# Another order of attention stages, centring and normalisation inside the interleaved steps of a convolution and attention kernel

### What is the reference?

```python
mu, var = x.mean(axis=1), x.var(axis=1)               # over the channels of a pixel
x1 = (x - mu) * rsqrt(var + EPS) * ln_g + ln_b
x2 = silu(dw_conv3(x1))
s = dw_conv5(x2) + dw_conv7_dilated(x2) + dw_conv_1x9(x2) + dw_conv_7x1(x2)
s = s * sigmoid(x2.mean(axis=(2, 3)) @ w_gate.T)
m = einsum('oc,bchw->bohw', w_mix, s)
m = group_norm(m, 8) * gn_g + gn_b
x = x + 0.1 * (s + alpha * silu(m))
# attention over channels, 8 heads of 8 channels, N = 3136 pixels
q, k, v = std_weight(qkv_w) @ x + qkv_b
attn = softmax(l2_normalize(q) @ l2_normalize(k).T * temperature)
out = x + std_weight(proj_w) @ (attn @ v) + proj_b
```

### What does the change do?

No operation is added or removed: calls change places within each engine's program. `attention(s)` is the stage s of the attention of the pair before, `final` its output product, `skip` the gated skip of a group, `mix` the mix product of a group, `keep_mix` its copy out of PSUM; `gn_ps` is the product that averages the group statistics. In the steps, TensorE's attention products 4, 5, 8 and 9 move up, centring slots 2 and 3 move behind the last mix and behind the group-statistics product, VectorE's stages 3 to 6 stand directly behind a skip, and the sums and normalisations of slots 1, 2 and 3 change places.

```diff
 # GpSimd
                         one_root(i - 1, 1)
-                        one_root(i - 1, 2)
                         if i < PAIRS:
                             group_root(h * PAIRS + i)
+                        one_root(i - 1, 2)
 # TensorE
                     for g in range(GROUPS):
                         if front:
                             transposes(g)
-                        if back and g in (4, 5):
-                            attention(g)
+                        if back and g in (3, 4, 6):
+                            attention({3: 4, 4: 5, 6: 8}[g])
                         if front and g:
                             mix(g - 1)
-                        if g in (2, 4, 6):
+                        if g in (2, 4):
                             centre_next(g // 2 - 1)
-                        if back and g in (1, 2):
-                            attention({1: 0, 2: 2}[g])
-                    if back:
-                        attention(8)
+                        if back and g in (1, 2, 6):
+                            attention({1: 0, 2: 2, 6: 9}[g])
                     if front:
                         mix(GROUPS - 1)
+                    centre_next(2)
                     if back:
-                        attention(9)
                         final(0)
+                    if not front:
                         centre_next(3)
                     if front:
                         pe.wait_ge(gnstat, n + 1)
                         nc.tensor.matmul(gn_ps, gnavg, gst[:, 0:2], start=True, stop=True).then_inc(gn_ready, 1)
+                        centre_next(3)
 # ScalarE
-                        if back and g == 5:
+                        if front and g and g != GROUPS - 1:
+                            keep_mix(g - 1)
+                        if back and g == 4:
                             act.wait_ge(max_ready, prev + 1)
                             nc.scalar.activation(ex[:, :], lg[:, :], ACT.Tanh,
                                                  bias=sm[:, 0:1]).then_inc(tanh_ready, 1)
-                        if front and g:
-                            keep_mix(g - 1)
-                        if g in (2, 4, 6):
+                        if g in (2, 4):
                             square_next(g // 2 - 1)
                         if back and g == GROUPS - 1:
                             act.wait_ge(wpa_ready, prev + 1)
                             nc.scalar.activation(wpa[:, :], small[:, S_WPA:S_WPA + C], ACT.Copy).then_inc(wpa_kept, 1)
+                        if front and g == GROUPS - 1:
+                            keep_mix(g - 1)
                     if front:
                         keep_mix(GROUPS - 1)
+                    square_next(2)
                     square_next(3)
 # VectorE
                     for g in range(GROUPS):
-                        if back and g:
-                            attention(g)
+                        if back and g in (1, 2, 5):
+                            attention({1: 1, 2: 2, 5: 6}[g])
                         if front:
                             skip(g)
                             if g in SQ_SLOT:
                                 mix_square(SQ_SLOT[g])
+                        if back and g in (2, 3, 4):
+                            attention(g + 1)
                         if g in (3, 5):
                             normalise_next(g // 2 - 2)
                             sums_next(g // 2 - 1)
+                        if g == 6:
+                            normalise_next(1)
                     if back:
                         attention(7)
                     if front:
                         mix_square(SQ_V[-1])
-                    normalise_next(1)
-                    sums_next(2)
+                    if not front:
+                        sums_next(2)
...
                         if back:
                             keep_final(0)
-                        normalise_next(2)
+                        sums_next(2)
                         dve.wait_ge(gn_root, n + 1)
...
-                    if not front:
-                        normalise_next(2)
                     for g in range(GROUPS):
                         if back and not (front and g == 0):
                             keep_final(g)
                         if front and g >= 2:
                             skip_sum(g - 2)
                         if g == 1:
+                            normalise_next(2)
+                        if g == 2:
                             sums_next(3)
-                    normalise_next(3)
+                        if g == 5:
+                            normalise_next(3)
```

### What did one profiled run look like?

One profiled execution on the slowest core, in us unless ns is written; L12 is line 12 of the kernel. 1 busy time (PEld: TensorE's weight loads), 2 busy tenths in 40 slices (PEclk: granted clock), 3 DMA queues, 4 the chain that ended last, 5 costly groups with the idle time before them and its releaser, 6 DMA issues.

```text
span 1359.1 us, 25002 instructions
## 1 busy us (share of the span) xinstructions
PE 1218.3 (90%) x8358; PEld 724.3 (53%) x8358; DVE 921.0 (68%) x1940; ACT 582.9 (43%) x1111; POOL 131.8 (10%) x134
## 2 busy tenths in 40 slices
PE   5665999999999888989988599999999997999896
PEld 5663544544444466666665444454444455565554
DVE  4888666666666478788777666666666645767765
ACT  2332233233233566666555123323323346766762
POOL 4000000000000023333333300000000000000000
PEclk9886999999999899999999699999999998999998
DMA  9755444444444314355544374444444400233212
GB/s 162 157 115 206 136 129 122 135 132 123 131 134 112 48 28 138 121 143 143 143 96 96 107 263 129 126 132 131 125 130 134 127 23 1 96 143 142 98 48 96
DMA packets 141542, 163.07 MB, mean 120 GB/s; under 512 B 67536, under 2 KB 133328, under 8 KB 137504
## 3 DMA queue, kind: packets, MB, share of 16 engines
q1 hardware_dynamic: 140400, 161.80, 43.0%
q10 hardware_dynamic: 1072, 0.35, 0.2%
HBM read 135.94 MB, written 26.18 MB: 119 GB/s over the span
## 4 chain that ended last, share of the span: by engine, by line
issue 43%; PE 33%; DVE 19%; ACT 2%; POOL 2%; DMA 1%; DVEq 0%; POOLq 0%; ACTq 0%; SPq 0%
PE ps L638 18%; PE ps L623 3%; PE ps L616 3%; DVE zs L1100 2%; DVE xball L1298 2%; PE ps L693 2%; DVE zs L1204 2%; DVE xball L1352 2%; PE ps L784 2%; PE ps L719 2%; DVE sg L1070 2%; POOL rstd L550 2%; DVE var L1192 2%; DVE xball L1218 1%; DMA xs<-x 1%
## 5 line engine op out<-in xcount | busy, mean ns | idle before, releaser
L909 ACT ACTIVATE zs<-ps 127x448 f32 (+1 forms) x128 | 120.7, 943 | 431.1 <-PE ps L638 431.1
L638 PE MATMUL ps<-xs,tabs 128*128 128x432 f16 (+3 forms) x1344 | 251.5, 343 | 4.1 <-DVE xs L1151 3.2
L638 PE MATMUL ps<-xs,mb 128*128 128x432 f16 (+3 forms) x1344 | 249.7, 342 | 0.0
L1147 DVE CAST xs<-xs 128x448 f16<-128x448 f32 x128 | 50.4, 394 | 213.0 <-ACT xs L903 213.0
L638 PEld LDWEIGHTS ps<-xs,tabs 128*128 128x128 f16 x1344 | 126.7, 98 | 125.7 <-issue 18.5
L638 PEld LDWEIGHTS ps<-xs,mb 128*128 128x128 f16 x1344 | 126.4, 98 | 120.0 <-issue 21.4
L1131 DVE TENSOR_TENSOR xs<-zs,xs 128x448 f16<-128x448 f16 (+1 forms) x128 | 118.7, 927 | 19.4 <-DVE xs L1128 12.0
L784 PE MATMUL ps<-xball,ftb 128*128 128x448 f32 x224 | 109.6, 613 | 15.8 <-DVE ftb L1289 9.4
L1148 DVE TENSOR_REDUCE xsum<-xs 128x448 f32 (+1 forms) x128 | 115.3, 901 | 0.0
L719 PE MATMUL ps<-sg,mixT 128*128 128x448 f32 x224 | 109.6, 571 | 5.0 <-ACT sg L957 4.9
L550 POOL TENSOR_TENSOR rstd<-var,k 128x8 f32<-128x8 f32 x56 | 94.3, 1683 | 167.9 <-DVE var L1195 167.9
(11 more groups left out here) (151 smaller groups left out, 1519.8 us busy)
## 6 DMA issues: line engine op xcount, KB each, us to landing
xball<-x SPq DMA_DIRECT2D x20, 1568.0 KB, 9.3
tabs<-tabm_dram SPq DMA_DIRECT2D x64, 448.0 KB, 3.5
mb<-tabm_dram SPq DMA_DIRECT2D x64, 448.0 KB, 3.8
y<-xball SPq DMA_DIRECT2D x15, 1568.0 KB, 5.8
tabs<-tab_dram SPq DMA_DIRECT2D x64, 168.0 KB
mb<-tab_dram SPq DMA_DIRECT2D x64, 168.0 KB
xs<-x SPq DMA_DIRECT2D x8, 896.0 KB, 6.4
xs<-x SPq DMA_DIRECT2D x8, 672.0 KB, 5.4
```

What stands on the lines that cost most here:

```text
L638: mm = nc.tensor.matmul(bank[:, cols(lo, hi)], tm[j][:, a, o:o + P], x2h[:, j % 2, b, cols(lo + d, hi + d)], start=(n_ == 0), stop=(n_ == ...
L909: nc.scalar.activation(channel(c)[0:VALID, :], ps[0:VALID, 2 + j % 2, 0:COLS], ACT.Copy).then_inc(conv_kept, 1)
```

### What were the times without the change?

| | |
|---|---|
| time, median of 3 | 1360.61 us (1360.53 to 1361.75) |
| profiled execution | 1360.93 us, its span 1359.1 us |
| TensorE (PE) busy | 1218.3 us (90%) |
| VectorE (DVE) busy | 921.0 us (68%) |
| ScalarE (ACT) busy | 582.9 us (43%) |
| GpSimd (POOL) busy | 131.8 us (10%) |
| mean granted TensorE clock | 0.953 of full speed |

### What was expected?

The prediction took VectorE as nearly the limit in the first half and TensorE's order as deciding the second. First half even, second half 10 us slower: 1360.6 + 10 gives 1371 us, range 1349 to 1387.

### What happened to the run time?

The kernel now needs 1.5% more time.

The kernel became slower: 1382.79 us (median of 4, 1381.84 to 1386.23) against 1361.18 us for the kernel before on the same chip. The ratio is 1.0152, its 95% interval 1.0131 to 1.0173.

A forecast was written before the change was run, and what follows sets the result against it.

The forecast's parts named there:

- The direction: Whole kernel: chances given were slower 0.60, within 0.2% 0.11, faster 0.29; forecast time 1371 us.
- the stall in front of mix 2: Second half, TensorE: waits 0.6 us for a copy, runs the fourth-stage product 0.4 us; mix 2 starts about 1257.8, not 1256.59.
- the products in front of mixes 5 and 6: Second half, TensorE: two attention products wait ahead of mixes the group statistics need; no size of its own.
- the three terms: Second half: mix 2 stall and products before mixes 5 and 6, against softmax ahead of one skip; net 1.5 us a step.
- First half, counted as even: First half: statistics lose 0.85 us sums, norm product 1.79 us centring; against them VectorE's root and exponential waits; net nothing.
- VectorE as nearly the limit: First half: VectorE, also normalising the second half's input, is busy 26.38 us of a 33 us step, so nearly the limit.
- The way to the other side: If mixes have slack and first-half attention and norm product waits close, each step there saves about 2 us: 1347 us; faster 0.29.

### Why was the prediction wrong?

The main cause of the 21.6 us lies in the second half: TensorE runs its queue in program order, and the change put attention products that wait for VectorE in front of mix products. With TensorE's four moved attention products (stages 4, 5, 8 and 9) put back alone, a second-half step at full clock fell from 29.49 to 27.35 us, below the 27.80 us of before, its seven steps in the trace fell from 210.6 to 191.4 us, and the kernel from 1382.8 to 1370.6 us. The second cause is the first half: VectorE waits 1.16 and 0.85 us a step for two of GpSimd's roots (the inverse square roots by which it normalises the second half's input, slot by slot), which it did not wait for before. In the trace the seven steps of the second half lost 13.1 us, those of the first half 7.8 us, the rest 1.7 us.

- **The direction** was forecast as slower, 1371 us; measured 1382.8 us, +21.6 us where +10 us was expected.
- **Second half, the stall in front of mix 2** (the mix product of group 2 of a step). Forecast: the product of attention stage 4, moved in front of it, stands 0.6 us for a VectorE copy and then runs 0.4 us, so that mix 2 slips by 1.2 us and the logits with it. Measured: a stand of 0.68 us, a product of 0.49 us, a slip of 1.17 us, and with products 4 and 5 put back alone the step fell by 1.16 us. This mechanism held.
- **Second half, the products in front of mixes 5 and 6.** Named, but priced together with the rest at 1.5 us net a step. With products 8 and 9 put back alone the step fell by 0.97 us; what moved earlier on ScalarE and VectorE gives 0.45 us back, since product 8 does not wait there for the exponentials, for which it waited 1.15 us before. 1.16 + 0.97 - 0.45 = 1.68 us, measured +1.69. Seven steps make 11.8 us where 10 us were forecast, a small miss; steps with half-clock stretches add the rest of the 13.1 us. Only the stall in front of mix 2 had been worked out, so that the net of the three terms came out so near is in part luck.
- **First half, counted as even: this is the step that failed.** The forecast set 0.85 us of sums and a centring product of 1.79 us, both moved out of the way of the group statistics, against VectorE's new waits for a root and for the exponential, and called them even because VectorE's work stays the same. Measured at full clock: +1.59 us a step; in the seven steps, +7.8 us. VectorE's waits give the terms: for roots 3.3 us before and 5.3 us after, for the exponential none and 0.4 us, against 1.2 us saved on the last attention product. The credit was hardly VectorE's to have. In a step at full clock it waited only 0.56 us for the product of the group statistics, and 0.47 us after the change, so freeing TensorE of the centring gave it 0.1 us; and the sums were moved, not removed. The 1.79 us were read where the clock stood at 0.50 (610.5 to 613.9 us); at full clock that product took 1.13 us. Only in the five half-clock steps of before, where VectorE waited 1.39 us, did the move give 0.9 us; without these steps the change would have cost about 11 us, an estimate (7 x 1.59). The waits count in full: putting the normalisation of slot 1 back alone gave 1.30 us a step, that of slot 2 with its sums and root 1.13 us.
- **VectorE as nearly the limit.** The forecast took a row of 33 us for a step; that step was 37.58 us long. Its busy share, 80%, is the same in both, but in that row TensorE was busy 29.95 us, more than VectorE's 26.38, so the share did not show which engine sets the step. The runs do: the step gets shorter where one of VectorE's new waits goes, and not where TensorE's products 4 and 5 are put back (38.56 us), and a step of the changed kernel in which a half-clock stretch raised TensorE's busy time from 32.5 to 33.8 us still took 38.33 us.
- **The way to the other side** supposed that the first-half waits for the attention products and the norm product would close. The one for the last attention product (1.2 us) did close on VectorE, and stays closed with slot 1 put back; but the slot 1 normalisation that stands in front of that stage put 1.16 us of wait in its place.
- **The range** (1349 to 1387 us) held the time, though one of the two halves was forecast at nothing.

The Trainium skill, Perfetto Trace Analysis, section "Optimization Strategy", says to find the gaps between the slices of the engine that is to be sped up, and what each of them waits for. The trace agrees for the first half: the list of VectorE's waits (3.3 us for roots before, 5.3 us after; 1.2 us for the attention product before, none after) points to the loss, where the times of TensorE's products did not.

### What carries over to other kernels?

When an instruction is moved up in an in-order queue, ask when its input is ready at the new place; if it is not, everything behind it waits too, and the price is the slip of the first item behind that others need. Which engine's queue sets a step is not read from busy shares alone (here VectorE was busy 30.1 of 36.7 us and TensorE 32.7, and VectorE's waits were the ones that counted); put one wait back and see whether the step moves. Then add up that engine's own waits before and after, and take no credit for work that leaves another engine's path unless the first was waiting for it. A stage that is waiting for a slow helper (here a root of 1.64 us on GpSimd) needs other ready work between its request and its use.

### What did the runs show of the hardware?

The granted clock of TensorE takes only two levels in these traces, 0.50 and 1.00 of full speed (1.2 and 2.4 GHz); 0.95 for a stretch is a mean of both. The Trainium skill, TensorE: Matmul & The Clock Gate, section "What's actually happening", says the same, that the gate knows just these two states; the trace agrees.

The eight traces differ in the order of instructions, and in how many of the seven first-half steps hold a half-clock stretch: five in the kernel before, two in the kernel after, none with slot 1's normalisation put back, six with products 8 and 9 put back. There is one trace of each kernel, so how much of this is the order and how much differs from run to run is not shown.

What such a stretch costs depends on where it falls. In the kernel before it fell on TensorE's centring and the group statistics behind it, VectorE's wait for them grew from 0.56 to 1.39 us, and the step took 37.5 to 37.6 us against 36.74 us. In the kernel after, one of the two fell behind the product of the group statistics, and its step took 38.33 us, like those at full clock. Second-half steps with such a stretch took 29.25 us instead of 27.80 us before, and 30.3 to 32.0 us instead of 29.49 us after.

So steps must be compared at the same clock: by all seven first-half steps the change costs 7.8 us, by the steps at full clock about 11.1 us, an estimate.
